# A two-layer decoder on eight cores: expert slots by a running count, expert weights stationary in the first product, a new order of the two lanes

### What does this kernel compute?

```python
def _L0_ffn_ref(x, gate_w, w1, w2):          # x: n, t=128, d=128
    k = int(EXPERT_CAP * t / NUM_EXPERTS)    # 2.0 * 128 / 8 = 32
    scores = jnp.einsum('ntd,de->nte', x, gate_w)
    probs = jax.nn.softmax(scores, axis=-1)
    probs = jnp.transpose(probs, (0, 2, 1))
    g, m = jax.lax.top_k(probs, k)
    xin = jax.vmap(lambda xb, mb: xb[mb])(x, m)
    h = jax.nn.gelu(jnp.einsum('nekd,edf->nekf', xin, w1))   # w1: 8, 128, 512
    h = jnp.einsum('nekf,efd->nekd', h, w2)
    weighted = g[..., None] * h
    flat_idx = (m + jnp.arange(n, dtype=m.dtype)[:, None, None] * t).reshape(-1)
    out = jnp.zeros((n * t, d), dtype=jnp.float32).at[flat_idx].add(weighted.reshape(-1, d))
    return out.reshape(n, t, d).astype(jnp.bfloat16)
```

### Which lines change?

The round of 8 keeps only the maxima and marks them in place; the marked matrix is transposed, `< 0` gives a mask, a product with a triangular matrix counts the chosen tokens up to each token, and comparing that count with 1 to 32 gives the one-hot matrix. Its copy weighted by the probabilities is transposed for the scatter. The first product has w1 stationary (128x128) and the chosen tokens as 64 moving columns, so its result is already turned and Gelu writes the tile that the second product reads. All strings of TURNS are new.

```diff
     "pe":
-        "00000100111001100011000011bb0111101100100dd01dd110dd01dddd01dd1dddddddddddddddd1dd01dd00100000h00000"
-        "00010011011110011001111101111111110d1ddd00d1d0101hhh0h101cccccc10010ggggg000110ee010fff0111a01bb1bbb"
-        "1bb01c0001000ff0ff10111011011ddd10dd100001000000010011111011111111101000001001001101010111111",
+        "0000001010110101001000011b0111101001100cc01cccccccc0cc01cccc011cccc1c0c01cc0100010100010000001001001"
+        "0111110110101011111111010bb0fffff1hh101001hhh1001010gg0gggg01110fff1110b1bb1bb1bb01c0001000ff0ff1011"
+        "1011011ddd10dd101000000100111110111111010100101000101001100001010111111",
...
-            def f_spread(g):
-                pe.wait_ge(*at(g, "f_idxm"))
-                mm(bank[g][1][:], ones_row[0:BE0, :], idxm[g], start=True, stop=True).then_inc(sig("f_bc", g), 1)
+            def f_marks_t(g):
+                pe.wait_ge(*at(g, "f_gsub"))
+                pe.wait_ge(*at(g, f"f_topw{CAP // 8 - 1}"))
+                tr(bank[g][1][:, 0:BE0], small[0][g][:], ident[0:BE0, 0:BE0]).then_inc(sig("f_st", g), 1)
+
+            def f_count(g):
+                pe.wait_ge(*at(g, "f_mask"))
+                mm(bank[g][0][:, 0:BE0], tri, sm[0][g][:, 0:BE0], start=True, stop=True).then_inc(sig("f_cum", g), 1)
...
-            def f_rows(g):
-                pe.wait_ge(*at(g, "f_rowsel"))
-                for n in range(2):
-                    last = mm(bank[g][3][:, 2 * GB * n:2 * GB * (n + 1)], small[3 + n][g][:], own_row,
-                              start=True, stop=True)
-                last.then_inc(sig("f_rows", g), 1)
+            def f_turn_back(g):
+                pe.wait_ge(*at(g, "f_weighted"))
+                for h in range(2):
+                    for b in range(GB):
+                        last = tr(bank[g][3][:, (GB * h + b) * P:(GB * h + b + 1) * P],
+                                  A03[g][:, 2 + b, h * P:(h + 1) * P], ident)
+                last.then_inc(sig("f_wt", g), 1)
...
-                        pe.wait_ge(*at(g, f"f_hid{p - 2}"))
-                    hidden = slice(n * HID0 // 2, (n + 1) * HID0 // 2)
-                    for e in (2 * p, 2 * p + 1):
-                        tokens = A47[g][:, 2 + e // 4, e % 4 * SLOT:(e % 4 + 1) * SLOT]
-                        rows = slice(e % 2 * SLOT, (e % 2 + 1) * SLOT)
-                        last = mm(bank[g][1 - p % 2][rows, hidden], tokens, w1[:, e, hidden],
+                        pe.wait_ge(*at(g, f"f_act{p - 2}"))
+                    e = 2 * p + n
+                    tokens = A47[g][:, 2 + e // 4, e % 4 * SLOT:(e % 4 + 1) * SLOT]
+                    for f in range(FT0):
+                        spot = n * FT0 * SLOT + f * SLOT
+                        last = mm(bank[g][1 - p % 2][:, spot:spot + SLOT], w1[:, e, f * P:(f + 1) * P], tokens,
                                   start=True, stop=True, skip_group_check=True)
...
-            def f_turn(p):
-                def step(g):
-                    pe.wait_ge(*at(g, f"f_act{p}"))
-                    for f in range(FT0):
-                        last = tr(bank[g][1 - p % 2][:, f * P:(f + 1) * P], HFW[g][:, 2 + p % 2, f * P:(f + 1) * P],
-                                  ident)
-                    last.then_inc(sig(f"f_t{p}", g), 1)
-                return step
...
-                f_xt, f_gates, f_prob_t, f_spread, f_gather, f_rows,
-                *halves(f_up, 0), *halves(f_up, 1), f_turn(0), f_turn(1), *halves(f_up, 2), *halves(f_up, 3),
-                f_turn(2), f_down(0, 0), f_down(0, 1), f_turn(3), f_down(0, 2), f_down(0, 3),
+                f_xt, f_gates, f_prob_t, f_marks_t, f_count, f_gather,
+                *halves(f_up, 0), *halves(f_up, 1), f_turn_back, *halves(f_up, 2), *halves(f_up, 3), *quarters(f_down, 0),
                 *quarters(f_down, 1), f_add,
...
-                    dve.max_index(topi[g][:, k], topv[g][:, k], src[:]).then_inc(sig(f"f_topi{r}", g), 1)
...
-            def f_index(g):
-                dve.wait_ge(*at(g, f"f_topi{CAP // 8 - 1}"))
-                dve.tensor_copy(small[2][g][:, 0:CAP], topi[g][:]).then_inc(sig("f_idx", g), 1)
-                dve.wait_ge(*at(g, "f_idx"))
-                dve.tensor_tensor(idxm[g], spread(small[2][g][:, 0:CAP], 1, BE0), spread(own_col, 2, CAP), ALU.mult)\
-                   .then_inc(sig("f_idxm", g), 1)
...
-            def f_onehot(g):
-                dve.wait_ge(*at(g, "f_bc"))
-                dve.tensor_scalar(flat(A03[g][:, 0:2, :]), bank[g][1][:], tok_id, None, ALU.is_equal)\
+            def f_slots(g):
+                dve.wait_ge(*at(g, "f_st"))
+                dve.tensor_scalar(sm[0][g][:, 0:BE0], bank[g][1][:, 0:BE0], 0.0, None, ALU.is_lt)\
+                   .then_inc(sig("f_mask", g), 1)
+                dve.wait_ge(*at(g, "f_cum"))
+                dve.tensor_tensor(sm[1][g][:, 0:BE0], bank[g][0][:, 0:BE0], sm[0][g][:, 0:BE0], ALU.mult)\
+                   .then_inc(sig("f_slot", g), 1)
+                dve.wait_ge(*at(g, "f_slot"))
+                dve.tensor_tensor(flat(A03[g][:, 0:2, :]).rearrange("p (e b k) -> p e b k", e=NE0, b=GB),
+                                  spread(sm[1][g][:, 0:BE0].rearrange("p (b e) -> p e b", b=GB), 3, CAP),
+                                  spread(spread(slot_id, 1, GB), 1, NE0), ALU.is_equal)\
                    .then_inc(sig("f_onehot", g), 1)
...
-            def f_hid(p):
-                def step(g):
-                    dve.wait_ge(*at(g, f"f_t{p}"))
-                    dve.tensor_copy(HID[g][:, p, :], bank[g][1 - p % 2][:]).then_inc(sig(f"f_hid{p}", g), 1)
-                return step
...
+            def f_scatter(g):
+                act.wait_ge(*at(g, "f_wt"))
+                act.activation(HFW[g][:, 0:2, 0:W], bank[g][3][:].rearrange("p (h n) -> p h n", h=2), ACT.Copy)\
+                   .then_inc(sig("f_wt_sb", g), 1)
...
-            def f_scat(g):
-                pool.wait_ge(*at(g, "f_rows_sb"))
+            def f_weighted(g):
+                pool.wait_ge(*at(g, "f_onehot"))
                 apart(pool)
-                for b in range(GB):
-                    for h in range(2):
-                        n = 2 * b + h
-                        last = pool.tensor_scalar(HFW[g][:, h, b * P:(b + 1) * P], tok_row, sm[0][g][:, n:n + 1],
-                                                  sm[0][g][:, 2 * GB + n:2 * GB + n + 1], ALU.is_equal, ALU.mult)
+                pool.tensor_tensor(flat(A03[g][:, 2:4, :]).rearrange("p (b e k) -> p e b k", e=NE0, b=GB),
+                                   flat(A03[g][:, 0:2, :]).rearrange("p (e b k) -> p e b k", e=NE0, b=GB),
+                                   spread(sm[2][g][:, 0:BE0].rearrange("p (b e) -> p e b", b=GB), 3, CAP), ALU.mult)\
+                    .then_inc(sig("f_weighted", g), 1)
```

More of the change, by code:

```diff
@@ L59 @@
 PIECES = {
-    "shapes": {"ident": P, "tri": P, "strict": P, "head_mask": P, "head_cols": NH, "tok_id": 1, "tok_row": P,
-               "own_col": NE0 * GB, "own_quarter": 4, "own_row": 2 * GB, "before": NE1 * NE1,
+    "shapes": {"ident": P, "tri": P, "strict": P, "head_mask": P, "head_cols": NH, "slot_id": CAP, "before": NE1 * NE1,
                "normw": 1, "D2": NC, "convb": NC, "dtb": GB * HS, "xbq0": 1, "xbk0": 1,
@@ L80 @@
            "x_k_sb x_k_h c_xt_sb c_q_sb c_exp0 c_exp1 c_ot_sb "
-           "f_xt_sb f_gexp f_xi_sb1 f_act0 f_act1 f_act2 f_act3 f_y_sb0 f_y_sb1 f_add_sb "
+           "f_xt_sb f_gexp f_xi_sb1 f_act0 f_act1 f_wt_sb f_act2 f_act3 f_y_sb0 f_y_sb1 f_add_sb "
            "l_xt_sb l_ek l_v l_eq l_at_sb x_xt_sb x_q_sb x_q_h x_qs1 x_qs0 x_qs2 x_qs3 x_sum x_at_sb "
@@ L89 @@
     "norm_dve": " ".join(f"n{n}_res n{n}_stats0 n{n}_stats1 n{n}_mom n{n}_row0 n{n}_row1" for n in range(6)),
-    "pool": "m_rstd m_twice m_rd0 x_k_r1 x_k_m x_k_l n0_rstd c_mask c_resid n1_rstd f_scat n2_rstd l_resid "
+    "pool": "m_rstd m_twice m_rd0 x_k_r1 x_k_m x_k_l n0_rstd c_mask c_resid n1_rstd f_weighted n2_rstd l_resid "
             "n3_rstd x_resid n4_rstd n5_rstd",
@@ L93 @@
     "cross_dve": "c_max c_rsum c_pt_sb",
-    "choice_pe": "f_xt f_g f_pt f_bc f_xi f_rows f_up0 f_up1 f_t0 f_t1 f_up2 f_up3 f_t2 f_t3"
+    "choice_pe": "f_xt f_g f_pt f_st f_cum f_xi f_up0 f_up1 f_wt f_up2 f_up3"
                  " f_down0 f_down1 f_add",
     "choice_dve": "f_gmax f_gsub f_gsum f_grec f_prob f_pt_sb"
-                  + "".join(f" f_topv{r} f_topw{r} f_topi{r}" for r in range(CAP // 8))
-                  + " f_idx f_idxm f_rowsel f_onehot f_xi_sb0 f_rows_sb f_hid0 f_hid1 f_hid2 f_hid3",
+                  + "".join(f" f_topv{r} f_topw{r}" for r in range(CAP // 8))
+                  + " f_mask f_slot f_onehot f_xi_sb0",
     "linear_pe": "l_xt l_kv l_q l_ctx l_num l_at l_out",
@@ L119 @@
     "f_xt": (1, "f_xt_sb"), "f_g": (1, "f_gsub"), "f_pt": (0, "f_pt_sb"),
-    "f_bc": (1, "f_onehot"), "f_xi": (2, "f_xi_sb1"), "f_rows": (3, "f_rows_sb"), "f_up0": (1, "f_act0"),
```

(70 more changed lines are left out.)

### Where does the old version spend its time?

How to read it: one execution, slowest core, us unless ns; L and a number is a source line. 1 busy time by engine, 2 the same in 40 slices (tenths; PEclk the granted TensorE clock), 3 DMA queues, 4 the chain that set the end, 5 groups by cost and what they waited for, 6 DMA issues and landing times.

```text
span 156.2 us, 3166 instructions; the slowest of 8 cores (154.6 to 156.2 us)
## 1 busy us (share of the span) xinstructions
PE 137.4 (88%) x1208; PEld 98.1 (63%) x1219; DVE 94.3 (60%) x336; ACT 68.3 (44%) x155; POOL 34.4 (22%) x56
## 2 busy tenths in 40 slices
PE   0189999999889999999998999999889999999960
PEld 0167976746545466577786556857455578989960
DVE  2266067785566987862262696698941364534693
ACT  3026699634333026303415422355388866654200
POOL 0405506445730100029310401600000101000011
PEclk9999998889999999999999999999999999999998
DMA  4989998970158000000000000000000000000002
GB/s 105 261 174 338 300 382 308 327 292 10 50 151 189 13 4 0 2 4 2 4 4 0 0 0 0 0 4 0 4 8 1 4 0 2 4 0 0 0 0 67
DMA packets 5046, 11.77 MB, mean 75 GB/s; under 512 B 546, under 2 KB 3560, under 8 KB 4648
## 3 DMA queue, kind: packets, MB, share of 16 engines
q1 hardware_dynamic: 5032, 11.59, 24.9%
HBM read 10.50 MB, written 1.05 MB: 74 GB/s over the span
## 4 chain that ended last, share of the span: by engine, by line
PE 65%; DVE 17%; issue 4%; ACT 4%; DMA 4%; POOL 2%; SPq 1%; POOLq 0%; DVEq 0%; ACTq 0%
PE bank L840 7%; DVE sm L900 6%; PE bank L465 6%; PE bank L859 6%; PE bank L647 4%; PE bank L420 4%; DMA w_mamba<-in_w_mamba 4%; PE bank L618 4%; PE bank L427 4%; PE bank L432 3%; PE bank L502 3%; PE bank L792 2%; PE bank L445 2%; PE bank L630 2%; PE bank L438 2%
## 5 line engine op out<-in xcount | busy, mean ns | idle before, releaser
L1524 POOL TENSOR_TENSOR sm<-mv,neg_half 128x2 f32<-128x2 f32 x12 | 8.5, 708 | 78.7 <-DVE mv L908 78.7
L420 PE MATMUL bank<-w_shapes 128*128 128x512 bf16 x68 | 19.0, 381 | 0.7 <-issue 0.5
L1488 ACT ACTIVATE HF<-bank,w_shapes 128x256 f32<-128x256 f32 x24 | 9.9, 471 | 8.9 <-PE bank L859 5.8
L1340 ACT ACTIVATE A<-bank 128x256 f32<-128x256 f32 (+1 forms) x14 | 5.3, 381 | 16.2 <-PE bank L427 4.8
L840 PE MATMUL bank<-T,w_mixture 128*128 128x256 f32 x48 | 12.3, 385 | 0.0
L900 DVE TENSOR_REDUCE sm<-bank 128x4 f32<-128x512 f32 (+2 forms) x20 | 11.0, 599 | 1.5 <-PE bank L438 0.9
L859 PEld LDWEIGHTS bank<-w_mixture,HF 128*128 128x128 f32 x96 | 11.6, 192 | 0.3
L859 PE MATMUL bank<-w_mixture,HF 128*128 128x128 f32 x96 | 11.6, 276 | 0.0
L924 DVE TENSOR_SCALAR X<-R,mv,sm 128x128 f32<-128x128 f32 x24 | 7.8, 368 | 4.5 <-POOL sm L1524 4.4
L420 PEld LDWEIGHTS bank<-w_shapes 128*128 128x128 bf16 x79 | 7.4, 103 | 5.0 <-issue 0.6
L465 PE MATMUL bank<-T,w_taps 128*128 128x256 f32 (+3 forms) x32 | 9.9, 458 | 0.0
(11 more groups left out here) (222 smaller groups left out, 281.7 us busy)
## 6 DMA issues: line engine op xcount, KB each, us to landing
w_choice<-in_w_choice SPq DMA_DIRECT2D x1, 2064.0 KB, 15.1
w_choice_down<-in_w_choice_down SPq DMA_DIRECT2D x1, 2048.0 KB, 19.4
w_mixture<-in_w_mixture SPq DMA_DIRECT2D x1, 1552.0 KB, 23.7
KS<-k_parts SPq DMA_DIRECT2D x4, 192.0 KB, 4.0
w_select<-in_w_select SPq DMA_DIRECT2D x1, 672.0 KB, 20.6
w_conv<-in_w_conv SPq DMA_DIRECT2D x1, 512.0 KB, 6.8
k_parts<-KPART SPq DMA_DIRECT2D x4, 128.0 KB, 2.0
w_mamba<-in_w_mamba SPq DMA_DIRECT2D x1, 400.0 KB, 5.7
```

Of the source, the lines that this page charges most:

```text
L420: mm(bank[g][k][:], dense[:, 0:P], dense, start=True, stop=True)
L1340: act.activation(dst(g), bank[g][k][0:rows, 0:cols], ACT.Identity if bias is not None else ACT.Copy, scale=scale, **kw).then_inc(sig(step, ...
L1488: act.activation(HFW[g][:, e % 4, f * W:(f + 1) * W], bank[g][e % 2][:, f * W:(f + 1) * W], ACT.Gelu, bias=piece["b1"][:, FT1 * e + f:FT1 ...
L1524: pool.tensor_tensor(sm[6][g][:, 0:GB], mv[g][:, :, 1], neg_half[:], ALU.pow)\
```

### What were the times without the change?

| what | value |
|---|---|
| time, median of 3 runs | 158.94 us (158.35 to 159.28) |
| the profiled execution's own time | 158.31 us |
| span of its slowest core | 156.2 us (8 cores: 154.6 to 156.2) |
| TensorE matmul busy | 137.4 us (88%), 1208 instructions |
| TensorE weight load busy | 98.1 us (63%), overlaps the matmuls |
| VectorE busy | 94.3 us (60%) |
| ScalarE busy | 68.3 us (44%) |
| GpSimd busy | 34.4 us (22%) |
| chain that ended last | PE 65%, DVE 17%, issue 4%, ACT 4%, DMA 4% |
| granted TensorE clock by core | 0.973 to 0.988 |

### What was expected?

VectorE's selection was taken to bound the chain until lane 0's gather, then TensorE to lane 1's final product of the stage; 1.5 us added work against 2.5 us of waiting saved gave 157.9 us, range 153.5 to 161.5.

### Faster or slower?

Run time went down by 1.5%.

The changed kernel takes 156.26 us (median of 10 runs, 155.63 to 158.15) against 159.03 us for the kernel before in the same comparison: ratio 0.985, 95% interval 0.980 to 0.989.

What follows compares the result with a forecast made beforehand.

Steps and rivals of the forecast that it cites:

- the likeliest case: Whole kernel: 1.5 us added and 2.5 us of waiting saved, about 1.0 us less; faster by over 0.5% had chance 0.52.
- TensorE's own work: Expert layer: first product paced by weight loads, 14.1 us instead of 7.8; transposes 5.0 us go, 1.2 us come back.
- The other way out: First expert product: loads hide and 64 columns cost 0.06 us, time near 153 us; no chance of its own given.
- The net of that work: TensorE in the expert layer: 6.3 us more, less 3.8 for transposes and 1.0 for small index products, +1.5 us.
- The selection: Ahead of each lane's gather: index searches and spreading replaced by 0.8 us of steps; gather about 1 us earlier, up to 2.
- nearly every piece of the chain is TensorE: From lane 0's gather at 57.1 us to lane 1's final product of the stage, ending at 84.0 us, TensorE limits.
- The merge: Order of the two lanes: 63 idle products instead of 79, some 3.4 us less filler; 2.5 us of waiting saved counted.
- The third term: The merge of the lanes: 16 fewer idle products, some 3.4 us less filler, trusted only in part.
- Slower by 3 us: Lane 1, staggered and held behind weight loads, carries 3 us through later stages, 162.0 us; slower by over 0.5%: 0.30.

### Why was the prediction right, and which term was mis-sized?

The change made the kernel faster by 1.5% (156.26 against 159.03 us); 157.9 us with a range of 153.5 to 161.5 us had been forecast from 158.94 us, and the likeliest case was 1.0 us faster.

**The main cause.** What these runs can settle of the gain is made by the new order of the two lanes, and only with both new steps in it: the selection by a running count instead of indices, and the first expert product with its weights stationary. The order puts lane 1 further back (14.7 instead of 6.0 us between the lanes' last products of the expert layer), so that lane 0's linear attention, the next layer, is computed inside lane 1's experts: from lane 1's last product of the expert layer to the end of the kernel it takes 69.0 instead of 72.2 us. All eight cores show this, and so does every kernel that was tried: 68.8 to 69.0 us in the new order, 72.2 to 72.3 us in the old one, whatever the steps. The price is a later end of lane 1's expert layer, and the steps decide how much later. With the old steps in the new order, idle products in the waits and the clock up, it was 9.4 us later and the kernel took 166.07 us; with the new selection alone or the new product alone 5.0 us later; with both 1.7 us. So 1.7 - 3.2 = -1.5 us on that core. The steps without the order are a loss: both new steps in the old order took 161.15 us, 2.3% more than the kernel before. The orders of these test kernels were made by hand from the two given ones; whether a better one exists for the old steps was not tried. The order was also changed ahead of the expert layer, and what that part gives by itself was not taken apart.

**TensorE's own work: the mechanism right, 1.1 us short.** It was said that the first product, with 128x128 weights and only 64 moving columns, would be paced by its loads at 0.11 us and take 14.1 us instead of 7.8. Its busy time was 15.2 us, 0.119 us a record. In the chain that ended last, where the pieces follow each other without overlap, 96 of its records take 10.64 us, 0.111 us each, so the pace was met, and the forecast set a pace beside a busy time of 7.8 us. The other way out, the loads hidden and 64 columns at 0.06 us, did not come; by the forecast's own terms it would have been 151.5 us (7.7 us for the product), not 153. The Trainium skill's page "TensorE: Matmul & The Clock Gate", section "LDWEIGHTS (loading the stationary operand)", has the load's time depend on the 128 columns and not on the partitions; this case agrees: in the timeline of the kernel before four loads of 16x128 took 0.52 us, as four of 128x128 did.

```profile
58.04 0.52 PEld L601 LDWEIGHTS bank<-w_shapes,small 16*128 16x128 f32 x4
```

The transposes were put at 5.0 us going and 1.2 us coming back, as measured.

**The net of that work: the sign right, the size too small.** +1.5 us had been summed up: 6.3 more for the first product, 3.8 less for transposes, 1.0 less for the small index products. By busy time these are 7.4, 3.8 and 0.8 (2.0 to 1.2 us), so +2.8 us; in the old order, where nothing else pays for it, lane 1's experts ended 3.1 us later.

**The selection: the size right, its place on the path only in part.** The gather, which collects an expert's tokens, was to come 1 us earlier, up to 2 us with the waits; from the transpose of the probabilities to the gather lane 0 took 6.1 instead of 8.1 us. Not all of it is the steps' doing: with the selection by indices in the new order it was 7.4 us, so 0.7 us came with the order. That this lies on the path is true only in an order without idle products in front of the gather: with both new steps in the old order the gather began at 47.3 instead of 47.9 us after the kernel's first matmul. It had also been said that behind lane 0's gather nearly every piece of the chain is TensorE. The chain of the kernel before goes through lane 1's selection on VectorE there, from 62.7 to 65.9 us:

```profile
62.73 0.28 DVE topv L1121
...
65.18 0.69 DVE HT L1133
```

**The merge: the mis-sized term.** The third term was 16 fewer idle products, 3.4 us less, of which a part was trusted: 2.5 us of waiting saved. The count was right (79 to 63) but it is not what the order brings. Idle products are put where TensorE would wait, so their number says what waiting is left, not what the lanes save each other. That lanes further apart fill each other's waits was right; the saving is the 3.2 us behind the expert layer. Against it stand 1.7 us on lane 1, where the forecast had 1.5 us of added work. That these two are close is luck. Lane 0's gather begins 3.3 us earlier, and from there to lane 1's last product it takes 4.9 us longer: 2.8 us of added busy time and 2.6 us of the next layer's work are 5.4 us, of which 0.5 us was won back. On that core the net is 1.5 us, where 1.0 had been forecast.

**What stays open: 1.3 of the measured 2.8 us.** One core of the profiled execution before stood at a granted clock of 0.81 from 25 to 35 us, the same core at 1.00 after the change. Cores 4 to 7, whose clock before was 0.973 to 0.979, ended 2.1 to 3.5 us earlier after the change, counted from the first matmul; cores 0 to 3, at 0.987 to 0.988, only 1.3 to 1.8 us. So the clock ahead of the expert layer is the likely rest. It was not tested: for no other execution of the kernel before on that chip are the cores' clocks on record, and on the chips of the experiments, where the kernel before kept at least 0.989 and took 157.01 and 157.58 us, the changed kernel was not timed.

**What the forecast held against itself.** Slower by 3 us had been said to come through lane 1's delay being carried to the end. The delay came (1.7 us) but the stretch behind it was 3.2 us shorter: 2.6 us of lane 0's products no longer stand there.

**Overlooked: what the new product takes away besides the transposes.** The first expert product's result no longer goes TensorE, ScalarE, TensorE, VectorE before the second. With the old product in an otherwise changed kernel the time was 160.0 us, and TensorE was idle for 4.05 of 30 us in the expert layer against 0.37 us; 2.4 us of that were waits for Gelu and for VectorE's copy. The new form is 7.4 us busier by itself, and in the new order still the faster one (by 3.2 us on core 2). In the old order, where both new steps together lost, it was not tried alone.

### What carries over to other kernels?

A list of steps and the order in which two lanes take them have to be judged together: here either alone cost 2 to 6%, both together gained 1.5%. When an order is judged from a trace, look for the distance between the lanes at a fixed point and for the time from the last lane's stage to the end; the number of idle products and the busy shares don't show it. A busier form of a product (weights stationary, few moving columns) can win in a stage limited by TensorE if it takes a round trip over two other engines out of it, as it did here in the new order.

### What did the runs show of the hardware?

One wait can hold TensorE's clock down for more than 20 us. With the selection by indices put back into the changed kernel TensorE was busy for 0.21 us of the 2 us from 50 to 52 us, and the granted clock then stood at 0.50 (1.2 GHz) until about 77 us; the kernel took 167.6 us. Eighteen idle products more, in the waits for the indices, brought it to 163.84 us, and three of eight cores to a clock of 0.990 to 0.992 and a span of 155.5 to 156.5 us, where the five others stood at 0.970 to 0.975 and 160.2 to 161.2 us. That idling halves the clock and activity brings it back is what the Trainium skill's page "TensorE: Matmul & The Clock Gate" states in "Part 1: The HAM clock gate (the "warmup" mystery)"; the cores that fell agree with it. Not every core did fall, and that was not expected. With the idle products, two cores were both busy for 1.41 us of 2 us at about the same point of the program, and one fell to 0.50 behind it while the other stayed at 1.00. With all the old steps in the new order and no idle products put in for the longer waits, one core was busy for only 0.70, 0.60 and 0.48 of 2 us in three stretches and stayed at 1.00 throughout, while another core of the same execution fell twice and had a mean of 0.943. The changed kernel has its thinnest stretches at 1.5 to 1.6 us busy of 2 (core 2, 46 to 50 us) and stayed at 1.00 there.
